# Half-group signals before the row turns, and two bias products moved up, in a fused attention and feed-forward kernel

## What was changed

`norm_rows` and `norm_lin` on VectorE now signal `rows_normed` twice for a group, after batches 0 and 1 and after batches 2 and 3. `turn` on TensorE waits for each half, transposes that half's four tiles (batch outside, column half inside, where the column half was outside before), and signals once at the end as before. In `first_linear` the bias products of batches 0 and 2 are issued ahead of the wait for `residual_added`; those of batches 1 and 3 stay ahead of their batch's products. The number of instructions that compute is the same. For `k` = 0 the waits for `features_ready` and `x_after_ffn1` still stand ahead of every bias product.

```diff
--- before.py
+++ after.py
@@ -1213,9 +1213,11 @@
                     last = dve.bn_aggr(mv2[s][:, t, :], bs2[s][:, t, :])
                 last.then_inc(mean_var_made[s], 1)
 
-            def norm_group(s, first):
+            def norm_group(s, first, half_made=None):
 
                 for t in range(GB):
+                    if t == GB // 2 and half_made is not None:
+                        last.then_inc(half_made, 1)
                     b = first + t
                     last = dve.tensor_scalar(yn[s][:, t, :], xs[:, row(b), :].rearrange("p o d -> p (o d)"),
                                              mvx[:, row(b), 0:1].rearrange("p o d -> p (o d)"), rs1[:, row(b)],
@@ -1229,7 +1231,7 @@
             def norm_rows(i, s):
                 if not isinstance(i, int) or i >= 1:
                     dve.wait_ge(rows_turned[s], 4 * i)
-                norm_group(s, (2 * i + s) * GB).then_inc(rows_normed[s], 1)
+                norm_group(s, (2 * i + s) * GB, rows_normed[s]).then_inc(rows_normed[s], 1)
 
             def stats_lin(i, k, s):
                 for half in range(2):
@@ -1246,7 +1248,7 @@
                     for t in range(2 * half, 2 * half + 2):
                         last = dve.tensor_scalar(yn[s][:, t, :], LIN[s][:, t, :], mv2[s][:, t, 0:1], rs2[s][:, t:t + 1],
                                                  ALU.subtract, ALU.mult)
-                last.then_inc(rows_normed[s], 1)
+                    last.then_inc(rows_normed[s], 1)
 
             def lin(i, k, s):
                 stats_lin(i, k, s)
@@ -1695,15 +1697,13 @@
             stage_end(pe, "pe", 2)
 
 
-            def turned(s):
-                for c in range(KC):
-                    for t in range(GB):
-                        last = pe.transpose(YT[s][:, c, t * L:(t + 1) * L], yn[s][:, t, c * P:(c + 1) * P], ident[0:L, 0:L])
-                return last
-
             def turn(i, k, s):
-                pe.wait_ge(rows_normed[s], 4 * i + k + 1)
-                turned(s).then_inc(rows_turned[s], 1)
+                for half in range(2):
+                    pe.wait_ge(rows_normed[s], 2 * (4 * i + k) + half + 1)
+                    for t in range(2 * half, 2 * half + 2):
+                        for c in range(KC):
+                            last = pe.transpose(YT[s][:, c, t * L:(t + 1) * L], yn[s][:, t, c * P:(c + 1) * P], ident[0:L, 0:L])
+                last.then_inc(rows_turned[s], 1)
 
             def first_linear(i, k, s):
 
@@ -1711,10 +1711,16 @@
                     pe.wait_ge(features_ready[s], 4 * i + 1)
                     if not isinstance(i, int) or i >= 1:
                         pe.wait_ge(x_after_ffn1[s], i)
-                else:
+                def bias(t):
+                    mm(LIN[s][:, t, :], ones3[:, :], b1parts[:, k, :], start=True, stop=False)
+
+                bias(0)
+                bias(2)
+                if k > 0:
                     pe.wait_ge(residual_added[s], 3 * i + k)
                 for t in range(GB):
-                    mm(LIN[s][:, t, :], ones3[:, :], b1parts[:, k, :], start=True, stop=False)
+                    if t % 2:
+                        bias(t)
                     for c in range(KC):
                         last = mm(LIN[s][:, t, :], hT[s][:, c, t * L:(t + 1) * L], wffT[:, 2 * k, c, :],
                                   start=False, stop=(c == KC - 1))
```

## What the kernel has to compute

```python
def qlora_linear(x, q, scale, bias, la, lb):
    w = (q / 7.5 - 1.0) * repeat(scale, 16, axis=1)
    return x @ w.T + bias + (x @ la.T) @ lb.T

h = x                                   # layer-normed rows
for blk in range(3):
    i0, i1 = 2 * blk, 2 * blk + 1
    y = qlora_linear(h, ...[i0])        # "first linear"
    y = layernorm(y, gamma[blk], beta[blk])
    y = gelu(y)
    y = qlora_linear(y, ...[i1])        # "second linear"
    h = y + h                           # "residual"
```

## The kernel as it stood

| | |
|---|---|
| time, median of 3 runs (lowest to highest) | 1227.3 us (1223.8 to 1229.3) |
| the profiled execution's own time | 1225.0 us |
| its span | 1223.2 us |
| stage 2, first product to last product of the residual path | about 413 to 654 us |
| TensorE busy, 586 to 644 us | 51.59 of 58 us, granted clock 1.00 |
| VectorE busy, 586 to 644 us | 38.13 of 58 us |
| ScalarE / GpSimd busy, 586 to 644 us | 9.88 / 13.58 of 58 us |
| TensorE idle ahead of the turns of normed linear rows (PE, 24 times) | 20.8 us in all |

### Its profile

One profiled execution on the slowest core, in us unless ns is written; L12 is line 12 of the kernel. 1 busy time (PEld: TensorE's weight loads), 2 busy tenths in 40 slices (PEclk: granted clock), 3 DMA queues, 4 the chain that ended last, 5 costly groups with the idle time before them and its releaser, 6 DMA issues.

```text
span 1223.2 us, 30795 instructions
## 1 busy us (share of the span) xinstructions
PE 1063.7 (87%) x9234; PEld 768.0 (63%) x9234; DVE 868.5 (71%) x2318; ACT 529.1 (43%) x953; POOL 512.8 (42%) x879
## 2 busy tenths in 40 slices
PE   6789999999999698989898669999999999756665
PEld 5567788777778466665664336676666666534444
DVE  4555656656666357576758669999999999578887
ACT  4313233222223211111113436666666666668886
POOL 1235444444444122222212034555555555566664
PEclk8779999999999899999999979999999999979998
DMA  8623222333223100000003686777777776640000
GB/s 227 160 62 94 83 84 86 94 94 94 86 81 91 31 1 1 0 0 0 0 1 69 138 173 152 161 169 163 163 161 166 163 163 142 201 133 26 26 26 31
DMA packets 121107, 116.08 MB, mean 95 GB/s; under 512 B 44868, under 2 KB 114023, under 8 KB 121063
## 3 DMA queue, kind: packets, MB, share of 16 engines
q1 hardware_dynamic: 119430, 115.20, 37.9%
q10 hardware_dynamic: 1632, 0.34, 0.1%
HBM read 79.15 MB, written 36.00 MB: 94 GB/s over the span
## 4 chain that ended last, share of the span: by engine, by line
PE 58%; DVE 20%; issue 8%; ACT 5%; SPq 4%; POOL 2%; DMA 1%; DVEq 1%; POOLq 0%; ACTq 0%
PE bank L1561 27%; PE bank L1719 6%; DVE nm L1326 5%; PE bank L1847 5%; PE bank L1833 4%; PE bank L1802 4%; PE bank L1655 3%; DVE hT L1258 2%; PE bank L1644 2%; PE bank L1925 2%; DVE yn L1247 2%; ACT v_all L1054 1%; POOL rs L731 1%; DVE v_all L1446 1%; ACT v_all L1049 1%
## 5 line engine op out<-in xcount | busy, mean ns | idle before, releaser
L1326 DVE TENSOR_REDUCE nm<-bank 112x1 f32<-112x375 f32 x512 | 252.8, 539 | 33.9 <-PE bank L1802 33.1
L985 ACT ACTIVATE pT<-bank 125x448 f32<-125x448 f32 x384 | 184.9, 543 | 87.8 <-PE bank L1833 86.3
L1802 PE MATMUL bank<-ks,qs 96*128 96x375 bf16 x512 | 163.5, 332 | 8.9 <-DVE nm L1326 7.6
L1833 PE MATMUL bank<-qs,ks 128*128 128x112 bf16 x1536 | 137.9, 214 | 5.7 <-DMA qs<-mrow 5.4
L1833 PEld LDWEIGHTS bank<-qs,ks 128*128 128x128 bf16 x1536 | 111.9, 99 | 29.5 <-issue 5.4
L1847 PE MATMUL bank<-pT,vaug 125*32 125x112 f32 x3072 | 101.1, 264 | 0.6 <-ACT pT L985 0.5
L936 ACT ACTIVATE yT<-bank,bcol,gcol 128x448 f32<-128x448 f32 x48 | 32.2, 721 | 160.3 <-PE bank L1701 160.3
L1719 PE MATMUL bank<-wffT,hT 128*112 128x256 f32 x384 | 99.0, 391 | 0.0
L1561 PE MATMUL bank<-wv1T,ctxT 128*125 128x256 f32 x384 | 88.0, 379 | 0.0
L1561 PE MATMUL bank<-ctxT,wk1T 128*128 128x375 f32 x256 | 86.3, 479 | 0.0
L917 ACT ACTIVATE pr<-bank,ebias 112x375 f32<-112x375 f32 x32 | 18.3, 573 | 156.2 <-DVE ebias L1178 156.2
(11 more groups left out here) (206 smaller groups left out, 2298.1 us busy)
## 6 DMA issues: line engine op xcount, KB each, us to landing
k_parts_dram<-kp SPq DMA_DIRECT2D x192, 93.8 KB, 3.5
ks<-k_parts_dram SPq DMA_DIRECT2D x64, 281.2 KB, 4.1
cnat<-in_ctx_dram SPq DMA_DIRECT2D x32, 375.0 KB
ks<-k_parts_dram SPq DMA_DIRECT2D x64, 187.5 KB, 4.2
ks<-k_parts_dram SPq DMA_DIRECT2D x64, 93.8 KB, 3.8
q_parts_dram<-qp SPq DMA_DIRECT2D x48, 112.0 KB, 2.2
qs<-q_parts_dram SPq DMA_DIRECT2D x64, 84.0 KB, 3.4
x_stream<-in_x_dram SPq DMA_DIRECT2D x4, 896.0 KB, 13.6
```

Of the source, the lines that this page charges most:

```text
L985: act.activation(pT[:, u % 6, :], B3[u % 3][0:TP], ACT.Exp).then_inc(probs_made, 1)
L1326: dve.tensor_reduce(nm[:, h:h + 1], scores[0:L], AX_X, ALU.max, negate=True).then_inc(head_max_taken, 1)
L1802: mm(A3[h % 2 if first else h % 3], qs[par][0:KS, h * L:h * L + P], ks[par][0:KS, h * T:(h + 1) * T], start=True, stop=True).then_inc(max_ ...
L1833: last = mm(B3[c][:, j * L:(j + 1) * L], ks[par][:, h * T + c * TP:h * T + c * TP + P], qs[par][:, h * L:(h + 1) * L], start=True, stop=True)
```

## Measured

Run time stayed within half a per cent, down by 0.32%.

| | before | after |
|---|---|---|
| median of 6 runs (lowest to highest) | 1224.41 us (1222.97 to 1229.28) | 1220.96 us (1220.05 to 1223.52) |
| the profiled execution: time / span | 1225.0 / 1223.2 us | 1221.3 / 1219.5 us |
| ratio, 95% interval | | 0.9968 (0.9956 to 0.9980) |

The kernel is 3.5 us faster by the medians and 3.9 us by the ratio, within half a per cent.

What follows compares the result with a forecast made beforehand. Stage 2 was taken as paced by a loop through TensorE and VectorE, neither full. Gains of 3.2 and 1.9 us made 5.1, kept as 4.7 us for additional waits: 1227.3 to 1222.6 us, range 1217.5 to 1227.5 us.

Steps and rivals of the forecast that it cites:

- additional waits: In each turn of stage 2: an allowance for the added wait, lowering the summed gain from 5.1 us to 4.7 us.
- the first term: Stage 2, four half-steps in each of four pairs: 16 x 0.2 = 3.2 us gained.
- the second: Stage 2, one turn before the loop and three at changes of pairs: 4 x 0.47 = 1.9 us gained.
- The size of a half-step's gain: First linear after the residual wait: up to 0.22 us shorter, taken as 0.2 us for an exposed weight load.
- The room lets the two bias products run: Between blocks: half the transposes, about 0.5 us, move into the norm wait, so two bias products run under the residual.
- A change of pairs: TensorE waits 2.89 us for four normed tiles; half the turn, about 0.47 us, now fits under the norm's second half.
- the turn ahead of the turning back: In stage 2, this turn gains nothing, because the turning back waits for the residual.
- ScalarE's earlier GELU only wait longer: On ScalarE: the GELU comes earlier but only waits longer, with no gain counted.
- The strongest way to slower: 32 turns: second wait and bank alternation cost 0.3 us each, 9.6 us against 5.1 gained, 1231.8 us; slower by over 0.5%: 0.05.

## Looking back

### Why the prediction was right, and where a step of it failed

The prediction was 1222.6 us from 1227.3, a gain of 4.7 us; measured were 1224.41 and 1220.96 us, a gain of 3.5 us by the medians and 3.9 us by the ratio of 0.9968 (0.9956 to 0.9980). The time lies in the range and within half a per cent, as forecast.

**The main cause.** Stage 2 works through four pairs of groups. A half-step is the time on TensorE from one start that waits for VectorE's residual to the next; each pair has four. Between blocks TensorE's first linear starts when the residual ends, before and after. What stands behind that start became shorter, since two bias products of 0.11 us each run ahead of the wait: the 16 half-steps fell from 140.17 to 137.35 us, 2.82 us. With the bias products moved alone they fell to 137.40 us; with the half signals and half turns alone they stayed at 140.08 us. The half signals and half turns give the rest, where TensorE waits for a norm: a change of pairs, from the last residual-gated start of one pair to the first of the next, fell from 22.8 to 22.4 us.

How much each part gives shows best with TensorE's clock held up. For this, products without use filled TensorE's wait at the changes in both kernels, and in one trace of each no change of pairs then had a drop of the clock. The change was worth 4.97 us there: 2.71 in the half-steps, 1.15 at the three changes, 0.65 at the first turn, 0.39 in the last pair, 0.07 in the rest of the start. Without the filling, drops of the clock took 2.7 us back at the changes and gave 1.6 us in the start. All executions of the two together bear this out only roughly: they took 0.9946 and 0.9966 of the kernel before, 2.4 us apart, with intervals that overlap.

**That the total came out near** is in part luck. The prediction added up 3.2 us for 16 half-steps and 1.9 us for four half turns, 5.1 us, and took 0.4 us off for additional waits. Held against the 4.97 us, the first term was 0.5 us and the second 0.7 us too high, 0.65 us at the first turn and 0.39 us in the last pair were missing, and so were the 1.1 us that the clock took in all in the two traces.

**The size of a half-step's gain** was put at 0.2 us and was 0.17 to 0.18. The product moved out of third place saved the full 0.11 us, the one in first place only 0.05: from the start behind the wait to the next batch's bias product it took 1.01 us and takes 0.96.

**"The room lets the two bias products run"**, the claim that the early half of the turn makes place for them ahead of the residual's end, failed. With whole turns and early bias products the half-steps were as short, 8.53 and 8.61 us. The room was read from the length of the turn's row, 0.99 us; in that kernel the next product starts 0.82 to 0.83 us after the turn's start, and that left enough.

**A change of pairs** was to gain 0.47 us by half a turn that runs under the rest of the norm, and the turn ahead of the loop as much, four times in all. With the waits filled in both kernels a change gained 0.38 us (22.79 to 22.41 us). The same row length was halved here; half of 0.82 us is 0.41. The start, measured from the first turn, gained only 0.07 us. In it the clock rose to 1.00 7.5 us after the first turn in the changed kernel and 6.9 us in the other. An estimate from this: 0.6 us more at half speed cost about 0.3 us, so the half turn would have given some 0.4 us there too.

**The first turn of stage 2** was a missing term. Here too VectorE's norm now signals after two batches, and TensorE, which has nothing else to do, starts to turn 0.88 us after the norm's start instead of 1.53. That is 0.65 us, the same in all five traced kernels with half signals against all three without.

**The clock** was the other missing term, and the larger one. At the changes TensorE idles 2.9 us in the kernel before, and 2.0 us and then 0.2 to 0.3 us in the changed one. Its granted clock fell to 0.50 (1.2 GHz) around or just after that idling for about 3.4 us, at one of three changes before and at all three after, at 1.4 to 1.6 us each. So the three changes took 71.60 us instead of 70.04, although each alone is shorter. In the start it went the other way: the traced kernel before has a drop at 427 to 430 us and the changed one has none, 23.63 against 21.98 us. Filling the idling took the drops away: with 16 products without use in that wait the clock stayed at 1.00 at all three changes, a change took 22.4 us and the kernel 1217.29 us (four executions), 0.9946 of the kernel before. With 24 of them in the kernel before, the clock also stayed up at three of three. The filling makes a pair shorter as well, but the turn at the first change comes only 0.4 us earlier than without it (480.54 against 480.91 us), and its drop is gone too. The Trainium skill, "TensorE: Matmul & The Clock Gate", Part 1, says that the activity monitor behind this clock runs on its own time and does not start with the kernel; this agrees with drops that come at some changes of a kernel and not at others of the same shape, as at one of three before.

Why they came at every change after is settled in part. It isn't the split wait: with the whole turn put back at the changes all three still showed it, and the kernel took 1225.21 us. It doesn't seem to be the order of the products either: with two products added behind the wait, so that half-steps took 8.71 and 8.78 us again, one of three showed it and the kernel took 1221.33 us. What is left is the pace: the three traced kernels with fast half-steps and an unfilled wait have nine drops at nine changes, the three with slow ones three at nine. How the pace does it stays open. In the changed kernel the drops begin at 481.52, 539.56 and 597.58 us (from windows of 1 us), 58.0 us apart, and a pair takes 58.2 us, so that each next idle gap falls nearly where the last one fell. But with the bias products moved alone the drops at the changes also begin 58.0 us apart (482.44, 540.46, 598.48), though a pair takes 58.7 to 58.8 us there. That the gap meets the monitor at the same point each time is therefore argued, not shown. Whether the transposes on both sides of the gap have a part in it, no run tests.

**The last pair** gained 0.38 us, where the prediction had the turn ahead of the turning back gain nothing and ScalarE's earlier GELU only wait longer. For the turning back itself that is right. But in the last pair no further turn stands behind the turning back of the first group, and before the second linear waited there for the GELU, until 1.23 us after the turning back's start. Now the GELU is done in time, and it follows after 0.92 us.

**The strongest way to slower**, 0.3 us for the second wait and the alternating banks in each of 32 turns, had no such price. At a change of pairs the path runs through the turn, and there the second half of it, four transposes between the two banks, took 0.44 us to the next product, where the whole turn took 0.82 us: 0.03 us over half. In the half-steps TensorE waits for the residual behind the turn, so a small price would not show; with half signals and half turns alone they stayed at 8.70 and 8.78 us, and that kernel was 0.9979 (0.9966 to 0.9991) of the kernel before.

### What to carry to other kernels

Where a wait gates a chain of products, those that don't need the awaited data belong ahead of it, and the room for them is read from the distance of starts, not from the length of a pipelined row. A part that saves time in the steady loop can lose it elsewhere: the early bias products gave 2.8 us in the half-steps and were slower alone (1.0034), with a drop of TensorE's clock at every change of pairs. A signal sent earlier pays wherever an engine waits for it, so every such wait belongs in the sum, also the first one of a stage. Look at the granted clock around idle gaps of TensorE like those of 2.0 to 2.9 us here before adding up what a change brings. Filling them with products without use took the changed kernel from 0.9968 to 0.9946 of the kernel before, and the kernel before to 0.9966, about what the whole change brought.

### What the runs showed of the hardware that was not expected

- An idle gap of 2.0 us, broken by four transposes and followed by 0.2 to 0.3 us more, ended in a granted clock of 0.50 at three of three changes, and a like one with half signals and half turns alone at one of three; one of 2.9 us in the kernel before at one of three, and one of 2.9 us with the bias products moved alone at three of three. The length of the gap alone does not tell whether the clock falls.
- Two kernels with gaps of 2.9 to 3.0 us, the one with the bias products moved alone and the changed one with its whole turn put back at the changes, showed a longer drop once. A mean of 0.57 over 8 us is 6.9 us at 0.50, and that change took 25.84 or 25.85 us, where a whole turn without a drop takes 22.8.
- 16 products of bf16, 1.8 us of TensorE's time that nothing else needed, went into each wait; the clock stayed at 1.00, and each change took 1.4 to 1.5 us less.
